# An eleventh table looked up for half of the rows, with the id loads and the order of TensorE's work changed

### What does this kernel compute?

```python
# 512 rows; 26 tables of 1000, 1250, 12500 or 125000 rows x 128 floats; ids (512, 26)
e = jnp.stack([tbl_0[ids[:, 0]], ..., tbl_25[ids[:, 25]]], axis=1)       # 512 x 26 x 128
sd = jnp.einsum('bfd,bd->bf', e, x)                                      # with the dense row
ss = jnp.einsum('bfd,bgd->bfg', e, e)
pairs = ss[:, iu, ju]                                                    # 325 pairs, iu < ju
h = jnp.concatenate([x, sd, pairs, x], axis=1)                           # 512 x 607
h = jnp.maximum(h @ W_top1 + b_top1, 0.0)                                # 512 wide
h = jnp.maximum(h @ W_top2 + b_top2, 0.0)                                # 256 wide
y = h @ W_top3
```

### What does the change do?

The 1250-row table that comes eleventh by size is looked up for tiles 2 and 3 alone; for tiles 0 and 1 it is still gathered, so GpSimd issues 16 gathers for each of tiles 0 and 1, and 15 for each of tiles 2 and 3. `late` is now that whole half-width lookup (10 chunks, columns 256 to 511), with its own loads, splits and one-hots; the tenth table is looked up at full width before it. The first table's load is one transfer; the loads of table 1 and its ids are issued ahead of the ids' way through DRAM, and the ids of table 2 ahead of table 3. `layer1(0)` is spread between the products of tile 1, `layer2(0)` stands before `transposes(10)`, and the order around tile 3 is changed in three places.

```diff
--- before.py
+++ after.py
@@ -17,13 +17,15 @@
 QB = 4
 TABLE_ROWS = [12500, 1250, 125000, 12500, 1250, 1000, 12500, 1250, 1250, 12500, 12500, 1000, 1000, 1000,
               1250, 12500, 1250, 12500, 12500, 1250, 1000, 1250, 1250, 1250, 1000, 1000]
-NP = 10
+NFULL = 10
+NP = NFULL + 1
 
 
 PICKED = sorted(range(F), key=lambda f: TABLE_ROWS[f])[:NP]
-GATHERED = [f for f in range(F) if f not in PICKED]
+GATHERED = [f for f in range(F) if f not in PICKED] + PICKED[NFULL:]
 NGA = len(GATHERED)
-SLOTS = GATHERED + PICKED + [F]
+SLOTS = GATHERED + PICKED[:NFULL] + [F]
+HALF = NT // 2
 CH = [-(-TABLE_ROWS[f] // P) for f in PICKED]
 MAXCH = max(CH)
 ACT_CHUNKS = ((), (0, 1)) + tuple((ch - 2, ch - 1) for ch in CH[2:])
@@ -48,7 +50,7 @@
 def groups():
 
     out = []
-    for j in range(NP):
+    for j in range(NFULL):
         slot = NGA + j
         if out and slot % 2 == 1:
             out[-1].append(j)
@@ -124,7 +126,6 @@
         s_some = sem("s_some")
         s_less = sem("s_less")
         s_ids2 = sem("s_ids2")
-        s_half = sem("s_half")
         s_late = sem("s_late")
         s_hi = sem("s_hi")
         s_lo = sem("s_lo")
@@ -176,14 +177,14 @@
 
         def late_bank():
 
-            return flat(1)[:, 512:512 + NT // 2]
+            return flat(1)[:, 512:512 + HALF]
 
         def turn(kind, n):
             return TURNS.index((kind, n))
 
-        def slots(n):
-
-            return range(QB * n, QB * n + QB)
+        def slots(t, n):
+
+            return range(QB * n, min(QB * n + QB, NGA if t < T // 2 else NGA - 1))
 
         def used(j):
 
@@ -205,9 +206,13 @@
         def row_ids(j):
 
             if j < DIRECT:
-                return idp[:, j, :], s_idp[j], 16
+                return idp[:, j:j + 1, :], s_idp[j], 16
             b = (j - DIRECT) % BUF
-            return idq[:, b, :, :].rearrange("k s n -> k (s n)"), s_idq[b], 16 * ((j - DIRECT) // BUF + 1)
+            return idq[:, b, :, columns(j)], s_idq[b], 16 * ((j - DIRECT) // BUF + 1)
+
+        def columns(j):
+
+            return slice(0, NT) if j < NFULL else slice(HALF, NT)
 
         def kind(j):
             return sorted(set(CH)).index(CH[j])
@@ -248,18 +253,16 @@
                 load_ids(sp, j)
 
             load_ids(sp, 0)
-            half = CH[0] // 2
-            first = tables[PICKED[0]].rearrange("(p c) d -> p c d", p=P)
-            sp.dma_start(raw[:, 0, 0:half, :], first[:, 0:half, :]).then_inc(s_raw[0], 16)
-            sp.dma_start(raw[:, 0, half:CH[0], :], first[:, half:CH[0], :]).then_inc(s_half, 16)
+            load_table(sp, 0)
+            load_table(sp, 1)
+            load_ids(sp, 1)
             sp.wait_ge(s_less, 2)
             sp.dma_start(ids2, idq[0:NP, BUF - 1, :, :]).then_inc(s_ids2, 16)
-            load_table(sp, 1)
-            load_ids(sp, 1)
             load_table(sp, 2)
+            sp.wait_ge(s_ids2, 16)
+            load_ids(sp, 2)
             load_table(sp, 3)
-            sp.wait_ge(s_ids2, 16)
-            for j in range(DIRECT, BUF + DIRECT):
+            for j in range(3, BUF + DIRECT):
                 load_ids(sp, j)
             sp.dma_start(xT[:, :, :], x_t).then_inc(s_x, 16)
             next_table(BUF)
@@ -291,6 +294,8 @@
             pool.wait_ge(s_ids, 16)
             for t in range(T):
                 for k, f in enumerate(GATHERED):
+                    if k not in slots(t, k // QB):
+                        continue
                     if t >= ROW_TILES and k % QB == 0:
                         pool.wait_ge(s_tp, NB * (t - ROW_TILES) + k // QB + 1)
                     pool.indirect_dma_start(
@@ -308,7 +313,7 @@
                 t, n = i // NB, i % NB
                 k = turn("rows", i)
                 act.wait_ge(s_tp, i + 1)
-                fs = slots(n)
+                fs = slots(t, n)
                 copy(ET[:, P * t:P * (t + 1), fs[0]:fs[-1] + 1],
                      TP[k % 2][:, 0:len(fs), :].rearrange("d f p -> d p f")).then_inc(s_et, 1)
 
@@ -348,25 +353,22 @@
                 half = CH[j] // 2
                 if j == 0:
                     copy(hi[:, 0, 0:half, :], raw[:, 0, 0:half, :]).then_inc(s_hi, 1)
-                    act.wait_ge(s_half, 16)
                     copy(hi[:, 0, half:CH[j], :], raw[:, 0, half:CH[j], :]).then_inc(s_hi, 1)
                 else:
                     copy(hi[:, j % SPLITS, 0:CH[j], :], raw[:, j % BUF, 0:CH[j], :]).then_inc(s_hi, 1)
 
-            def picked(g):
+            def picked(g, cols=slice(0, NT)):
 
                 js = GROUPS[g]
                 first = NGA + js[0]
-                n = NT if g < len(GROUPS) - 1 else NT // 2
                 act.wait_ge(s_used, used(js[-1] + 1))
                 both = place(g).rearrange("d (k n) -> d n k", k=2)
-                copy(ET[:, 0:n, first:first + 2], both[:, 0:n, :]).then_inc(s_pc, 1)
+                copy(ET[:, cols, first:first + 2], both[:, cols, :]).then_inc(s_pc, 1)
 
             def picked_late():
 
                 act.wait_ge(s_late, 1)
-                copy(ET[:, NT // 2:NT, NGA + NP - 1], late_bank()).then_inc(s_pc, 1)
-                copy(ET[:, NT // 2:NT, NGA + NP - 2], place(len(GROUPS) - 1)[:, NT // 2:NT]).then_inc(s_pc, 1)
+                copy(ET[:, HALF:NT, NGA - 1], late_bank()).then_inc(s_pc, 1)
 
             def dense():
 
@@ -388,19 +390,19 @@
                     b = built(0, j, c)
                     if b > 1:
                         act.wait_ge(s_hot[0], b - 1)
-                    apart = dist[:, 0:w, :].rearrange("k s n -> k (s n)")
+                    apart = dist[:, 0:w, columns(j)]
                     nc.scalar.activation(apart, row, ACT.Abs, bias=key[:, kind(j), c:c + 1],
                                          scale=-1.0).then_inc(s_dist, 1)
                     act.wait_ge(s_dist, b)
                     if q + w > RING:
                         act.wait_ge(s_used, q + w - RING)
-                    nc.scalar.activation(hot[:, q % RING:q % RING + w, :].rearrange("k s n -> k (s n)"), apart, ACT.Relu,
+                    nc.scalar.activation(hot[:, q % RING:q % RING + w, columns(j)], apart, ACT.Relu,
                                          bias=1.0, scale=-1.0).then_inc(s_hot[0], 1)
 
             split_hi(0)
             split_hi(1)
             one_hot(1)
-            for j in range(NP):
+            for j in range(NFULL):
                 if j + 2 < NP:
                     split_hi(j + 2)
                 if 1 < j + 1 < NP:
@@ -412,8 +414,9 @@
                         features(i)
                     if j - 1 in [js[-1] for js in GROUPS]:
                         picked(group_of(j - 1))
-            picked(len(GROUPS) - 1)
+            picked(len(GROUPS) - 1, slice(0, HALF))
             features(7)
+            picked(len(GROUPS) - 1, slice(HALF, NT))
             picked_late()
             features(8)
             features(9)
@@ -427,8 +430,8 @@
             features(13)
             pairs(2)
             features(14)
+            relu1(2)
             features(15)
-            relu1(2)
             pairs(3)
             relu1(3)
 
@@ -508,7 +511,7 @@
                         dve.wait_ge(s_used, q + w - RING)
                     if j > 0 and made not in (0, *(m + 1 for m in slots_of_lo)):
                         dve.wait_ge(s_hot[1], built(1, j, c) - 1)
-                    nc.vector.tensor_scalar(hot[:, q % RING:q % RING + w, :].rearrange("k s n -> k (s n)"), row,
+                    nc.vector.tensor_scalar(hot[:, q % RING:q % RING + w, columns(j)], row,
                                             key[:, kind(j), c:c + 1], None, ALU.is_equal).then_inc(s_hot[1], 1)
                     if made in slots_of_lo and slots_of_lo.index(made) < len(los):
                         split_lo(*los[slots_of_lo.index(made)])
@@ -550,15 +553,14 @@
                 if g >= 3:
                     pe.wait_ge(s_pc, g - 2)
                 b = j % SPLITS
-                n = NT if j < NP - 1 else NT // 2
 
                 def main(c):
                     pe.wait_ge(s_hot[builder(j, c)], built(builder(j, c), j, c))
-                    nc.tensor.matmul(bank_of(j)[:, 0:n], hi[:, b, c, :], hot[:, (used(j) + c) % RING, 0:n],
+                    nc.tensor.matmul(bank_of(j), hi[:, b, c, :], hot[:, (used(j) + c) % RING, :],
                                      start=c == 0, stop=False)
 
                 def rest(c):
-                    nc.tensor.matmul(bank_of(j)[:, 0:n], lo[:, b, c, :], hot[:, (used(j) + c) % RING, 0:n],
+                    nc.tensor.matmul(bank_of(j), lo[:, b, c, :], hot[:, (used(j) + c) % RING, :],
                                      start=False, stop=c == CH[j] - 1).then_inc(s_used, 1)
 
                 if j == 0:
@@ -584,8 +586,12 @@
                 half = late_bank()
                 if cs[0] == 0:
                     pe.wait_ge(s_pc, len(GROUPS) - 1)
+                part = [k for k in range(LO_PARTS) if cs[-1] in lo_part(j, k)][0]
+                pe.wait_ge(s_hi, j + 2)
```

(28 more changed lines are left out.)

### What does the profiler show before the change?

How to read it: one execution, slowest core, us unless ns; L and a number is a source line. 1 busy time by engine, 2 the same in 40 slices (tenths; PEclk the granted TensorE clock), 3 DMA queues, 4 the chain that set the end, 5 groups by cost and what they waited for, 6 DMA issues and landing times.

```text
span 108.1 us, 3408 instructions
## 1 busy us (share of the span) xinstructions
PE 95.5 (88%) x1486; PEld 80.1 (74%) x1486; DVE 54.3 (50%) x116; ACT 51.9 (48%) x69; POOL 68.1 (63%) x72
## 2 busy tenths in 40 slices
PE   4979179999999999999999499988979989999891
PEld 4946057888888878889987388977867978786790
DVE  3497699997994899895000800803000920036201
ACT  4043599299999999999404221043002242300330
POOL 3788777878877777777777777777777770000000
PEclk9999976999999999999999958999999999999999
DMA  1799999898999997222212222211222210000000
GB/s 34 239 265 264 382 378 381 311 313 256 268 360 264 262 332 248 76 64 59 52 53 50 55 61 68 53 49 49 55 61 67 55 49 24 6 0 6 0 6 1
DMA packets 7013, 15.07 MB, mean 139 GB/s; under 512 B 1762, under 2 KB 2530, under 8 KB 6998
## 3 DMA queue, kind: packets, MB, share of 16 engines
q1 hardware_dynamic: 4950, 10.65, 31.0%
q0 software_dynamic: 2048, 4.20, 13.9%
HBM read 14.82 MB, written 0.02 MB: 137 GB/s over the span
## 4 chain that ended last, share of the span: by engine, by line
POOL 43%; PE 30%; issue 14%; DMA 8%; ACT 2%; DVE 0%; ACTq 0%; DVEq 0%
POOL rows L296 43%; PE GP L623 8%; DMA rows<-in_tbl,idx 6%; PE L L652 6%; PE L L697 5%; PE L L647 3%; PE TP L608 3%; PE GP L682 2%; DMA idx<-in_ids 2%; ACT h1T L336 1%; PE L L682 1%; PE TP L632 1%; PE TP L713 1%; ACT zT L304 1%; PE GP L666 1%
## 5 line engine op out<-in xcount | busy, mean ns | idle before, releaser
L296 POOL DMA_INDIRECT rows<-in_tbl,idx x64 | 67.2, 1050 | 20.4 <-issue 18.9
L557 PE MATMUL GP<-hot,hi 128*128 128x512 f32 x50 | 20.4, 429 | 3.7 <-ACT hot L397 2.3
L511 DVE TENSOR_SCALAR hot<-idq,key 128x1024 fp32r<-128x1024 int16 x27 | 20.6, 771 | 0.0
L449 DVE STREAM_TRANSPOSE G<-GP 128x672 f32<-128x672 f32 (+3 forms) x16 | 7.1, 484 | 26.2 <-PE GP L623 26.2
L561 PE MATMUL GP<-hot,lo 128*128 128x512 f32 x50 | 19.3, 410 | 0.0
L493 DVE TENSOR_TENSOR lo<-raw,hi 128x384 fp32r<-128x384 f32 (+2 forms) x30 | 15.9, 535 | 4.2 <-ACT hi L304 4.0
L304 ACT ACTIVATE hi<-raw 128x1024 fp32r<-128x1024 f32 (+2 forms) x11 | 11.3, 1030 | 8.4 <-DMA raw<-in_tbl 8.3
L557 PEld LDWEIGHTS GP<-hot,hi 128*128 128x128 f32 x50 | 9.9, 200 | 7.2 <-issue 2.7
L304 ACT ACTIVATE ET<-TP 128x512 f32<-128x512 f32 x16 | 9.5, 592 | 11.4 <-PE TP L608 11.4
L623 PE MATMUL GP<-ET 128*27 128x27 f32 x1024 | 13.6, 196 | 1.3 <-issue 1.2
L623 PEld LDWEIGHTS GP<-ET 128*27 128x27 f32 x1024 | 11.3, 108 | 4.6 <-issue 2.9
(11 more groups left out here) (55 smaller groups left out, 94.4 us busy)
## 6 DMA issues: line engine op xcount, KB each, us to landing
raw<-in_tbl SPq DMA_DIRECT2D x6, 512.0 KB, 8.1
idq<-ids SPq DMA_DIRECT2D x8, 256.0 KB, 9.2
raw<-in_tbl SPq DMA_DIRECT2D x3, 640.0 KB, 9.3
rows<-in_tbl,idx POOLq DMA_INDIRECT x64, 3.6
wp<-in_w_pairs SPq DMA_DIRECT2D x1, 702.0 KB
idp<-in_ids_picked SPq DMA_DIRECT2D x2, 256.0 KB, 5.5
raw<-in_tbl SPq DMA_DIRECT2D x2, 256.0 KB, 4.1
h1T<-in_w_dense SPq DMA_DIRECT2D x1, 512.0 KB, 7.1
```

The lines of the kernel that those rows point to most:

```text
L296: pool.indirect_dma_start(out=rows[:, t % ROW_TILES, k, :], out_offset=None, in_=tables[f], in_offset=bass.IndirectOffsetOnAxis(ap=idx[:, ...
L511: nc.vector.tensor_scalar(hot[:, q % RING:q % RING + w, :].rearrange("k s n -> k (s n)"), row, key[:, kind(j), c:c + 1], None, ALU.is_equa ...
L557: nc.tensor.matmul(bank_of(j)[:, 0:n], hi[:, b, c, :], hot[:, (used(j) + c) % RING, 0:n], start=c == 0, stop=False)
```

### How long did it take before?

| | before |
|---|---|
| time, median of 3 runs | 111.09 us (110.74 to 112.0) |
| profiled execution, its own time | 109.95 us |
| span of the profiled execution | 108.1 us |
| mean granted TensorE clock | 0.968 of full speed |
| TensorE matmuls busy | 95.5 us (88% of the span) |
| VectorE busy | 54.3 us |
| ScalarE busy | 51.9 us |
| GpSimd busy | 68.1 us, of which 67.2 us are the 64 indirect DMAs |
| bytes moved by DMA | 15.07 MB |

### Faster or slower?

Change in run time: +3.1%.

| | before | changed |
|---|---|---|
| time, median | 110.91 us (110.07 to 112.0) | 113.97 us (113.43 to 114.92) |
| profiled execution, its own time | 109.95 us | 114.92 us |
| span of the profiled execution | 108.1 us | 113.0 us |
| ratio | | 1.031, interval 1.020 to 1.042 |

The change makes the kernel slower by 3.1%.

A forecast was written before the change was run, and what follows sets the result against it. TensorE was taken to bound the kernel where the change acts, pausing for gathers afterwards only before batch 9. The terms 2.4 - 0.9 - 2.6 - 0.8 + 0.7 = -1.2 us gave 109.9 us, range 108.2 to 112.0.

The forecast's parts named there:

- those ids are asked for some 1.5 us sooner, which I put at -0.9 us: At the front: table 1 starts when its ids land, TensorE having idled 2.27 us; asking sooner was to save 0.9 us.
- afterwards it pauses for the gathers in one place, before batch 9: After tile 0, TensorE was said to wait for gathers only before batch 9, so fewer gathers pay only there.
- The added matmuls: On TensorE's path: the tenth table's other 256 columns, 20 matmuls at 0.12 us between starts, +2.4 us.
- Removed at batch 9: Before batch 9: TensorE, 1.5 us later, finds rows nearly landed; -1.5 us of wait, about -1.1 us of slow clock.
- smaller savings: Two transposes fewer, one short wait at the last gathers and better cover for the hidden layer: -0.8 us.
- given back at the pair transposes: Tile 0's pair transposes directly behind batch 9: waits for z and the zT copy, +0.7 us over the later order's saving.
- The wait for z: Behind batch 9: z comes 2.2 us after the products of tile 1 began, so about 0.7 us of waiting.
- Its split and one-hots lie on ScalarE and VectorE, which have room for them: The eleventh table's split and one-hots on ScalarE and VectorE were taken to fit; its matmuls replace the old late ones.
- The strongest way to slower: New waits before layer 1 of tile 0 bring the low clock back and the front gains nothing: about 112.2 us.
- the front's 0.9 us: At the front: the saving forecast from asking for table 1's ids some 1.5 us sooner, -0.9 us.
- the slow clock's 1.1 us: Behind the batch 9 wait: TensorE's slow running was to go, about -1.1 us.

### Why was the prediction wrong?

The forecast was 109.9 us, faster by 1%; measured were 114.0 us, slower by 3.1%.

- **The main cause.** In the changed kernel TensorE waits 3.99 us at 38.6 us for the gathered rows of batch 4 (the first four gathers of tile 1, the last of them gather 20) and then works at 1.2 GHz from 43 to 46.5 us, together some 5.6 us. (In a second profile of it the waits for rows were 1.18 us at batch 3 and 3.00 us at batch 4.) The rows are late mostly because GpSimd issues the gathers later: its issues are stretched by VectorE's operations beside them, above all the building of the one-hot matrices, which the new order of the loads packs without gaps. Gather 20 starts at 34.1 us instead of 31.7 and lands 3.0 us later than before. With shorter operations on VectorE (three quarters of the low parts of tables 1 to 4 left out) and the loads as in the changed kernel, gather 20 started at 31.6 us, the wait was gone, and the kernel took 110.5 us; 2.6 us of its 4.0 us earlier landing were the issue, the rest a quicker landing that no run explains. With batches 4 to 6 transposed one table later it took 111.5 us. And the new order of the loads put alone into the kernel before, with no added work, made that one slower too: 112.5 us, ratio 1.031.
- **The step that failed** is "those ids are asked for some 1.5 us sooner, which I put at -0.9 us", together with "afterwards it pauses for the gathers in one place, before batch 9". The size was fair: the head start was 2.2 us at batch 0 and 1.2 us ahead of batch 4, and in the kernel with the shorter VectorE operations, whose matmuls do not wait there, batch 4 comes 0.9 us sooner than before (38.75 us instead of 39.61). But the sum kept the gathers' timetable fixed while it moved the engines beside them, and so made a saving of what became a loss: a wait of 4.0 us and 1.6 us of low clock, in the place of -0.9 us. Before, the rows of batch 4 had landed 0.1 us ahead of its transposes, and the weight load had waited 0.23 us for them. That no matmul waited was read as room, and it was the edge.
- **The added matmuls**: +2.4 us forecast, +2.2 us measured. Right.
- **Removed at batch 9** (the wait and the slow clock behind it, -2.6 us), **smaller savings** (-0.8), **given back at the pair transposes** (+0.7): -2.7 us together. From batch 7 to the end the changed kernel is 1.9 us shorter. Right in kind, 0.8 us too large, and in part luck: TensorE was to come 1.5 us later to batch 9 and find the rows nearly landed, but it came there 7.4 us later (at 68.0 instead of 60.6 us), most of it because of the wait at batch 4, while the last gather of that batch started only 3.9 us later. The wait for z that I had put at 0.7 us was 0.21 us.
- **"Its split and one-hots lie on ScalarE and VectorE, which have room for them"**: VectorE has room for its own work, but a third engine was using that room. Whether the added table's own VectorE operations (at 53 to 57 us) matter was not tried alone; two gathers there took 1.35 and 1.10 us instead of 0.94. ScalarE had no room from 22 to 34 us, 11.9 of 12 us busy in both kernels, and TensorE waited 0.47 us for one of its one-hots at 37.4 us, of work that is not the added table's.
- **The strongest way to slower** named the low clock behind new waits before layer 1 of tile 0, 112.2 us. The low clock did come back, but at 43 us, behind another wait. (With the front's 0.9 us and the slow clock's 1.1 us added back, the prediction's own sum gives 111.9 us.)
- **What the table costs by itself.** With the loads at the front as before, the table alone took 112.5 us (ratio 1.030), and with the new orders around tiles 1 and 3 as well 113.4 us. So it does not pay either, and the two losses do not simply add. In the latter's trace there are 2.2 us of added matmuls and 0.6 us of wait at batch 5, and what the vanished wait at batch 9 saved was spent on two pauses of 1.30 and 0.71 us in the products of tile 0, in which TensorE waited for nothing that the profile shows. The longer one stands in both kernels with the table and the old front and in no other profile, so there the old front brought a loss of its own. Why these pauses are there stays open. The new orders around tiles 1 and 3 moved nothing that could be told from noise.

### What carries over to other kernels?

When a change makes one engine earlier or denser, look for every engine that it can hold up, and work out that engine's timetable again. Here GpSimd's first 20 gathers were a chain with no room at its end, and VectorE's operations lengthened single ones by up to 1 us and more.

Before taking a transfer's wait for zero, compare its landing with the moment of its use: a margin of 0.1 us in a chain of 30 us is a bound. Here no matmul waited, but the weight load in front of them did, for 0.23 us: read the waits of TensorE's weight loads beside those of its matmuls. And where a stalled batch can stand one step later at no cost, place it there: that alone took some 2.5 us off.

### What did the runs show of the hardware?

- An indirect DMA's issue on GpSimd took 0.94 us by itself and up to 2.0 us beside VectorE's operations in the changed kernel (2.46 us in both with the table and the old front). Most of the stretched ones ended either 0.12 to 0.16 us after a `tensor_scalar` one-hot, or some 0.82 us after the operation that ran when they began. In the second way `tensor_tensor` did it too: a gather beside three of them alone took 1.67 us in the kernel before, and one that began 0.13 us into another took 1.23 us in the changed kernel. The length depends on where the issue starts: in the changed kernel three gathers in a row, 15.25 to 21.6 us, each began about 0.07 us after a one-hot began, and each lost about 0.9 us or more; in the kernel before, gathers alternated between 0.94 and 1.73 us. How much of the loss is this phase, and how much VectorE's fuller schedule, the runs do not tell apart.
- From a gather's start to its landing it took up to 8.5 us while the table loads filled the DMA engines (share 1.0), and 2.5 us later on (share 0.2). For the same gather 20 it took 6.0 to 8.4 us in the different kernels.
- A wait of 3.99 us was followed by a stretch at 1.2 GHz from 43 to 46.5 us, which cost 1.6 us more. Waits for rows of 1.66, 2.25, 2.28 and 3.00 us in other kernels were followed by one too, waits of 0.54 to 1.70 us elsewhere were not, so the length of the wait alone does not say.
- The pauses in the products fell at the same matmuls in several kernels (the 331st and the 458th of TensorE's list, 127 apart), and a 16-KB load of instructions had ended shortly before (57.83 to 58.94 us, the pause to 60.38 us, with the front of before). That looks like TensorE waiting for its own code; it was not tested.
